# An eight-core sequence kernel in which instructions carry their last wait themselves

### Which function is being tuned?

```python
x = _layernorm(x + _L0_attn_ref(x, W_q, W_k, W_v, W_o))      # linear attention, phi = elu + 1
# _L0_ffn_ref:
q_in = _apply_rope(x); q, k = q_in @ Wq.T + bq, q_in @ Wk.T + bk; v = x @ Wv.T + bv
attn = softmax(where(causal, q k^T / sqrt(8), -inf)); ctx = attn @ v
x1 = layer_norm(x + ctx @ out_proj_w.T + out_proj_b, ln1_w, ln1_b)
gates = softmax(x1 @ gate_w.T + gate_b); top_gates, top_idx = top_k(gates, 2)
moe_out = sum over the two chosen experts of top_gate * (x1 @ expert_w.T + expert_b)
ffn = layer_norm(x1 + moe_out, ln2_w, ln2_b)
out = _layernorm(x + ffn)
```

### What does the change do?

In nearly every stage of every engine one wait instruction is dropped, and the instruction that does the work, the first where a stage has several, carries that wait itself through `_wait_ge`. Where a stage waits for several semaphores, the others stay instructions of their own ahead of it, in front of the one that is carried. The operations, their operands, the order of the stages and the increments are the same. The core of the diff, one or two cases for each engine:

```diff
 # TensorE
             def context_turned(b):
-                pe.wait_ge(ctx_ready.sem, ctx_ready.at(b))
                 for t in range(NT):
                     last = nc.tensor.transpose(chain_bank(b)[:, t * P:(t + 1) * P], ctx_t[:, t, :], ident)
+                    if t == 0:
+                        last._wait_ge(ctx_ready.sem, ctx_ready.at(b))
                 last.then_inc(c2_ready.sem, 1)
...
 # ScalarE
-                act.wait_ge(b_ready.sem, b_ready.at(s, slot + 1))
...
-                run(dst, src, ACT.Exp, scale=SCALE).then_inc(b_used.sem, 1)
+                run(dst, src, ACT.Exp, scale=SCALE)._wait_ge(b_ready.sem, b_ready.at(s, slot + 1)).then_inc(b_used.sem, 1)
...
 # VectorE
             def gate_sum(b):
-                dve.wait_ge(ge_ready.sem, ge_ready.at(b))
-                vec.tensor_reduce(gsum[:, :], ge[:, :, :], AX.X, ALU.add).then_inc(gsum_ready.sem, 1)
-                dve.wait_ge(gsum_ready.sem, gsum_ready.at(b))
-                vec.reciprocal(ginv[:, :], gsum[:, :]).then_inc(ginv_ready.sem, 1)
+                vec.tensor_reduce(gsum[:, :], ge[:, :, :], AX.X, ALU.add)._wait_ge(ge_ready.sem, ge_ready.at(b)).then_inc(gsum_ready.sem, 1)
+                vec.reciprocal(ginv[:, :], gsum[:, :])._wait_ge(gsum_ready.sem, gsum_ready.at(b)).then_inc(ginv_ready.sem, 1)
...
             def maxima(b, slot):
-                dve.wait_ge(a_ready.sem, a_ready.at(b, slot + 1))
...
-                                  AX.X, ALU.max).then_inc(a_used.sem, 1)
+                                  AX.X, ALU.max)._wait_ge(a_ready.sem, a_ready.at(b, slot + 1)).then_inc(a_used.sem, 1)
...
             def combine(b, ep):
...
-                dve.wait_ge(ex_ready.sem, ex_ready.at(b, ep + 1))
                 for i in range(2):
                     k = first + i
                     for t in range(NT):
-                        if k > 0:
+                        if k > 0 and i == 0:
                             dve.wait_ge(acc_ready[t].sem, acc_ready[t].at(b, k))
...
+                        if i == 0 and t == 0:
+                            done._wait_ge(ex_ready.sem, ex_ready.at(b, ep + 1))
+                        elif i == 1:
+                            done._wait_ge(acc_ready[t].sem, acc_ready[t].at(b, k))
...
 # GpSimd
             def inverse_root(mv, ve, rs, mv_ready, ve_ready, rs_ready, b):
-                pool.wait_ge(mv_ready.sem, mv_ready.at(b))
-                gp.tensor_scalar(ve[:, :].unsqueeze(2), mv[:, :, 1:2], EPS, None, ALU.add).then_inc(ve_ready.sem, 1)
-                pool.wait_ge(ve_ready.sem, ve_ready.at(b))
-                gp.tensor_tensor(rs[:, :], ve[:, :], half_neg[:, :], ALU.pow).then_inc(rs_ready.sem, 1)
+                gp.tensor_scalar(ve[:, :].unsqueeze(2), mv[:, :, 1:2], EPS, None, ALU.add)._wait_ge(mv_ready.sem, mv_ready.at(b)).then_inc(ve_ready.sem, 1)
+                gp.tensor_tensor(rs[:, :], ve[:, :], half_neg[:, :], ALU.pow)._wait_ge(ve_ready.sem, ve_ready.at(b)).then_inc(rs_ready.sem, 1)
...
 # SyncE, DMA
             def store(b):
-                sp.wait_ge(y_ready.sem, y_ready.at(b))
-                sp.dma_start(out_v[b, :, :, :], y[b % 2][:, :, :]).then_inc(stored[b].sem, 16)
+                sp.dma_start(out_v[b, :, :, :], y[b % 2][:, :, :])._wait_ge(y_ready.sem, y_ready.at(b)).then_inc(stored[b].sem, 16)
```

### What did one profiled run look like?

The page is one execution under the profiler, slowest core; times in us unless marked ns, Lnnn a source line. Parts: engine busy times, 40 slices in busy tenths (PEclk is TensorE's granted clock), DMA queues, the critical chain, the costliest instruction groups (busy, mean ns, idle before and its releaser), DMA issues.

```text
span 161.4 us, 3484 instructions; the slowest of 8 cores (155.5 to 161.4 us)
## 1 busy us (share of the span) xinstructions
PE 122.4 (76%) x970; PEld 97.7 (61%) x970; DVE 107.2 (66%) x318; ACT 63.9 (40%) x148; POOL 87.2 (54%) x113
## 2 busy tenths in 40 slices
PE   5448794499907989969999799999998893987000
PEld 1035461267606879848889588888987672866000
DVE  4100588845799699745948856678677378757971
ACT  0035500230430107662675565582858617124011
POOL 7997008350996008862446723648558775537042
PEclk9999999855895699999999999999999999699655
DMA  4892000005111300240005100000000000100102
GB/s 112 192 289 85 0 0 0 6 5 142 49 40 39 116 6 10 55 144 4 6 8 143 52 4 4 0 8 4 0 8 0 0 6 0 35 0 2 35 0 67
DMA packets 5509, 6.76 MB, mean 42 GB/s; under 512 B 369, under 2 KB 4721, under 8 KB 5362
## 3 DMA queue, kind: packets, MB, share of 16 engines
q1 hardware_dynamic: 5490, 6.54, 14.1%
HBM read 2.74 MB, written 0.52 MB: 20 GB/s over the span
## 4 chain that ended last, share of the span: by engine, by line
PE 46%; DVE 19%; issue 12%; DMA 11%; POOL 3%; ACT 3%; SPq 1%; DVEq 1%; POOLq 1%; ACTq 0%
DMA qk_st<-hl 7%; DMA x_in<-x 5%; PE bank L599 4%; PE bank L727 4%; PE bank L594 4%; PE bank L658 3%; PE bank L637 3%; DVE x_in L1440 2%; PE bank L642 2%; PE bank L591 2%; DVE xh L1265 2%; PE bank L561 2%; PE bank L480 2%; DVE st L1248 2%; DVE mx L1329 2%
## 5 line engine op out<-in xcount | busy, mean ns | idle before, releaser
L1329 DVE TENSOR_REDUCE mx<-bank 128x2 f32<-128x512 f32 (+1 forms) x48 | 31.4, 680 | 6.8 <-PE bank L602 3.3
L1004 ACT ACTIVATE shared<-bank 128x512 f32<-128x512 f32 x48 | 27.6, 594 | 18.0 <-PE bank L637 9.4
L1763 POOL TENSOR_SCALAR_AFFINE_SELECT shared<-shared 128x1024 f32<-128x1024 f32 x16 | 17.5, 1092 | 16.8 <-ACT shared L1004 16.6
L1744 POOL TENSOR_SCALAR ve<-mv 128x2 f32<-128x2 f32 x16 | 3.5, 219 | 38.1 <-DVE mv L1254 37.6
L727 PE MATMUL bank<-w_hl,x_hl 128*128 128x256 f32 x96 | 17.0, 296 | 0.0
L599 PE MATMUL bank<-qk_st 126*128 126x256 f32 x64 | 15.1, 327 | 0.1
L727 PEld LDWEIGHTS bank<-w_hl,x_hl 128*128 128x128 f32 x96 | 14.9, 206 | 0.0
L637 PE MATMUL bank<-qk_st 128*128 128x256 f32 x64 | 14.5, 317 | 0.0
L1265 DVE TENSOR_SCALAR xh<-u_lin,mv,rs 128x128 f32<-128x128 f32 x8 | 11.7, 2611 | 2.2 <-POOL rs L1746 2.2
L594 PE MATMUL bank<-qk_st 126*128 126x128 f32 x64 | 13.1, 330 | 0.0
L591 PE MATMUL bank<-above_b,ident_b 128*128 128x512 bf16 x16 | 6.6, 410 | 8.0 <-DVE mx L1329 5.4
(11 more groups left out here) (148 smaller groups left out, 273.9 us busy)
## 6 DMA issues: line engine op xcount, KB each, us to landing
qk_st<-hl SPq DMA_DIRECT2D x12, 256.0 KB
pack<-params SPq DMA_DIRECT2D x1, 1228.0 KB, 11.5
pack<-params SPq DMA_DIRECT2D x1, 770.0 KB, 12.8
x_in<-x SPq DMA_DIRECT2D x2, 256.0 KB, 5.7
out<-u_lin SPq DMA_DIRECT2D x4, 128.0 KB, 1.9
qk_st<-m_hl SPq DMA_DIRECT2D x16, 8.0 KB
pack<-params SPq DMA_DIRECT2D x1, 160.0 KB, 3.0
shared<-expert_b SPq DMA_DIRECT2D x1, 4.0 KB
```

The lines of the kernel that those rows point to most:

```text
L1004: run(dst, src, ACT.Exp, scale=SCALE).then_inc(b_used.sem, 1)
L1329: vec.tensor_reduce(dst, query_bank(b, slot)[:, :].rearrange("p (g x) -> p g x", g=heads), AX.X, ALU.max).then_inc(a_used.sem, 1)
L1763: gp.affine_select(out=blocks, in_=blocks, compare_op=ALU.is_ge, fill=0.0, base=0, pattern=[[0, 2 * G], [1, P]], channel_multiplier=-1).th ...
```

### What were the times without the change?

| what | before |
|---|---|
| median of 3 runs | 163.17 us (162.72 to 163.34) |
| span of the profiled execution's slowest core (core 7) | 161.4 us |
| spans of all eight cores in it | 155.5 to 161.4 us |
| PE busy | 122.4 us (76%), 970 matmuls |
| DVE busy | 107.2 us (66%), 318 instructions |
| ACT busy | 63.9 us (40%), 148 instructions |
| POOL busy | 87.2 us (54%), 113 instructions |
| the chain that ended last: issue | 12.1% of the span |
| DMA of `qk_st` on the chain | 6.8% of the span |

### What did the forecast say?

It took TensorE's matmuls to bound 50 to 120 us and issue time between small dependent steps the two ends. 55 hand-offs x 0.075 = 4.1 us, three quarters taken: 163.2 - 3.1 = 160.1 us, range 157.8 to 162.6.

### Did it help?

The changed kernel takes 153.74 us, the median of 4 runs (153.60 to 154.71), against 163.18 us before (162.72 to 163.34, 4 runs). The profiled execution shows it on every core: the spans fell from 155.5 to 161.4 us to 148.8 to 152.0 us, and their median from 159.45 to 150.25 us.

A forecast was written before the change was run, and what follows sets the result against it.

The forecast's parts named there:

- The mechanism and the price: At each hand-off of the chain, a wait instruction run after the releasing event costs about 0.075 us, which falls away.
- the count: About 40 hand-offs after 120 us and 15 before 50 us, 55 x 0.075 = 4.1 us.
- more can fall away: Where early semaphores now stand ahead of the carried one, further gain is possible; no size was given.
- the cut by a quarter: Some steps hidden by other chains, and carried waits may need some time to start: 4.1 us reduced to 3.1 us.
- every wait instruction costs its slot wherever it stands: Follow-up forecast, VectorE after 120 us: full queue, about 0.07 us per wait; added waits give 156.5 to 158 us.
- the order of the waits does it: Follow-up forecast, 33 stages: moving the late wait last, without carrying, gains 2 us or more, under 161.2 us.
- an instruction with a wait of its own no longer starts under the tail of the one before: VectorE's 48 maxima: 0.06 us each adds 2.9 us, ending at 166.1 us; slower by over 0.5% had chance 0.06.
- The middle: About 50 to 120 us, TensorE nearly full: dropped waits mostly run while the engine is busy, so no gain.

### Why was the prediction right or wrong?

**The main cause** of the 9.4 us is that wait instructions run behind a release left the path that sets the end: on the chain of waits of the slowest core 100 were run in the sequencers of VectorE, GpSimd and ScalarE before the change and 13 after, at about 0.073 us each. That is 6.4 us, an estimate from these rows. A table load that no longer waits adds 1.3 us and one instruction that is no longer held 0.4; the remaining 1.3 us have no source shown.

**The mechanism and the price were right.** The prediction said that a wait instruction run behind its releasing event costs about 0.075 us, and that this falls away where the work carries the wait. After the change the gap behind VectorE's sum in the last sequence's gating fell from 0.10 to 0.03 us, and behind the selection from 0.25 to 0.17. From the last logits to the last normalization the kernel took 13.65 us before and 11.59 after on the median core. The chain of waits of the slowest core lists 29 waits run in a sequencer there before and 6 after. Leaving out the 0.39 us of one held instruction (below), 1.67 us by 23 waits is 0.073 us each. The Trainium skill, Perfetto Trace Analysis, Sequencer-only Instruction (DRAIN, etc), has such an instruction hold the sequencer until its semaphore is there, and only then is the next one fetched and decoded; under DVE / Act Engine Instruction, an instruction with a wait of its own is decoded first and stands ready in a wait queue. The 0.10 against 0.03 us agree with that.

**The failed step is the count, a term of the sum mis-sized.** The prediction took "about 40 such hand-offs after 120 us and 15 before 50 us", 55 in all, one wait for each, nothing in between, and cut the sum by a quarter to 3.1 us. The chain of waits, counted over the whole span, runs 83 to 100 waits in the sequencers of VectorE, GpSimd and ScalarE before, on the eight cores, and 13 to 15 after: 69 to 85 fewer on each. The hand-offs at the two ends were counted about right: 16 to 18 with such a wait before 50 us, and after 120 us 28 to 36 on seven cores and 47 on the slowest. Three things were missing. About a third of all hand-offs have two to four waits behind one another; those that the change puts ahead of the carried wait can be run while the engine stands waiting, and most fell off the path as well. The prediction said that "more can fall away" there and put it at nothing. Between 50 and 120 us, also put at nothing, 13 to 21 waits were on the chain before and none after. And the cut by a quarter was not borne out: a carried wait takes 0.02 to 0.03 us where the wait instruction took 0.10, so nothing of the price is lost again. 69 to 85 waits at 0.073 us are 5.0 to 6.2 us (an estimate from these rows), against 3.1. That this is spread over the engines is shown from both sides: VectorE alone gives 2.4 us, and ScalarE, GpSimd and SyncE alone 3.1 us with the table load, and putting either back into the whole costs 3.9 and 4.3 us.

**Rivals.** That every wait instruction costs its slot wherever it stands is refuted: with 182 satisfied waits added back to VectorE, ahead of the carried ones, the kernel took 154.7 us, 1 us more, where 0.07 us for each would be 12.7 us. That the order of the waits does it is refuted for the stretch from the last logits to the last normalization: with the same order and all waits as instructions it took 13.48 us, against 13.65 before and 11.59 after. The whole kernel took 161.26 us then, 1.4 us less than before, without an interval; whether the order gives something elsewhere stays open. What costs is an instruction between the release and the work. That an instruction with a wait of its own no longer starts under the tail of the one before, 0.06 us lost at each of the 48 row maxima on VectorE, is shown by no run: they take 680 ns and overlap by 0.07 to 0.09 us before and after.

**A term was missing: the table load.** The prediction gave the start 15 hand-offs and nothing else. ScalarE's 1.28 us table load stood behind the first wait, at 10.88 us in the trace, and the matmuls behind it waited; with the wait carried it is run at 1.06 us. With only that activation changed, it starts 1.13 us after the first transposition instead of 2.46, and the kernel took 160.05 us, ratio 0.9897 (0.9791 to 1.0003). The trace gives 1.3 us for it. The Trainium skill, ScalarE: Activation LUTs, What ACT_TABLE_LOAD costs, has 1283 ns for the load, as the trace.

**The middle was given nothing, and it gave something.** From the first DMA of the scores' operands (at some 33 us) to that of the last sequence (at some 81 us) the kernel gained 1.3 us of 47.4, and 2.0 us in the 54 us from there to the first output DMA (at some 135 us), most of which lies before the 120 us from which the prediction counted. TensorE's own waits are not what was gained there: with TensorE alone changed that stretch took 53.94 us against 54.09, and the kernel gained 0.4 us (0.9922 to 1.0027).

**The parts do not add up, and that step wasn't in the sum at all.** VectorE alone gave 1.5%, TensorE alone 0.3%, the others alone 1.9%, together 5.6%. VectorE's and the others' hand-offs lie on one chain but also on paths side by side, and shortening one can hand the end to the other: in the stretch to the first output DMA VectorE alone gave 0.8 us, the others alone lost 0.4, and both together gave 1.8. On the slowest core issue time on the chain fell from 19.5 to 7.0 us, more than the 9.4 us that were gained. Another part of the excess can be the clock. After the change five of eight cores do the third sequence's expert matmuls at full clock, before the change one. The same window of 2 us after the change, first on core 0, then on core 6 (busy PE, PEld, DVE, ACT, POOL with counts, then PEclk, the granted clock):

```profile
130.00:132.00 2.00, 2.00 (x13) 1.07 (x12) 1.43 (x6) 1.14 (x4) 1.40 (x3) 1.00 0.09 26
```

```profile
130.00:132.00 2.00, 1.99 (x9) 2.00 (x10) 1.83 (x9) 0.19 (x1) 1.56 (x3) 0.50 0.23 66
```

The stage between the first output DMA and the last logits takes 5.88 to 5.90 us on the cores at full clock (2.4 GHz) and 7.08 to 7.35 on those that do a part of it at half (1.2 GHz); before the change it took 6.40 on the one core at full clock and 7.30 to 7.62 on the others. What brings the fall of the clock is not shown. Ahead of these matmuls TensorE had stood idle for 1.6, 0.7 and 0.6 us on the seven cores before the change, and for 0.9, 0.5 and 1.1 us after it, and after it this was so on all eight cores, those at full and those at half clock. So the idle time alone does not decide it, and no run changed it alone. And the slowest core, which sets the time, was one at half clock in both profiled executions, with 7.62 and 7.35 us for this stage: of its 9.4 us the clock there is 0.3 at most. How much of the excess of 2% is clock, and how much is paths that have to be shortened together, stays open.

### What carries over to other kernels?

Before counting hand-offs, count in the chain of waits how many wait instructions are run behind each release, engine by engine: each is 0.07 us here, and a stage with three satisfied waits behind a late one pays three. Let the work carry the wait that comes last and put the early ones ahead of it, and look at what is placed between a wait and its work (a table load) as well. If a change shortens several parallel chains at once, parts measured alone undersell it.

### What was not expected?

**A GpSimd instruction holds a VectorE one for its whole length.** In the kernel before, the product of the gates, 128x16 elements, took 0.55 to 0.58 us on all eight cores and 0.17 to 0.18 after. Before, GpSimd had begun a product 0.20 us ahead of it; with only the first activation changed, GpSimd's began 0.04 us behind it. GpSimd before, then both in that kernel:

```profile
147.66 0.74 POOL L1837 TENSOR_TENSOR u_lin<-u_lin,pack 128x256 f32<-128x256 f32 x1 [0.37 <-ACT u_lin L1056]
```

```profile
144.42 0.17 DVE L1422 TENSOR_TENSOR gate<-gsel,ginv 128x16 f32<-128x16 f32 x1
144.46 0.74 POOL L1836 TENSOR_TENSOR u_lin<-u_lin,pack 128x256 f32<-128x256 f32 x1 [0.70 <-ACT u_lin L1055]
```

Before, the gates' product ended at 148.42, 0.02 us behind GpSimd's end at 148.40. Which of the two begins first by a tenth of a microsecond is 0.39 us on the path, and it is why one changed activation at the start shortened the stretch from the last logits to the last normalization too, from 13.65 to 13.27 us, within 0.04 us on all cores. With VectorE put back the hold fell on the product before it (0.72 to 0.76 us on seven of eight cores), and with ScalarE, GpSimd and SyncE alone changed it did so on all eight. The Trainium skill, SBUF — State Buffer, SBUF: two separate sides, has an exclusive lock here: a VectorE instruction with two SBUF inputs against a GpSimd one that reads SBUF, whoever starts first. The trace agrees.

**TensorE's hand-offs shrink most, and count least.** From VectorE's product to the first matmul that needs it, before and after:

```profile
21.03 0.14 issue
21.16 0.59 PE bank L525 x4
```

```profile
19.10 0.04 issue
19.14 0.62 PE bank L530 x4
```

0.10 us less each, yet TensorE's 173 waits together gave 0.4 us, not told apart from nothing (0.9922 to 1.0027).
